# Slot tables of two routers built on TensorE instead of by scatter; load order and gate activations of two mixers

### What does this kernel compute?

```python
# router of the third block (E, K = 64, 8; CAP = 128); that of the first has 32, 4 and 512
topk_w, topk_idx = jax.lax.top_k(scores, K)
slot_expert = topk_idx.reshape(-1)
slot_token = jnp.repeat(jnp.arange(T), K)
onehot = jax.nn.one_hot(slot_expert, E, dtype=jnp.int32)
pos = (jnp.cumsum(onehot, axis=0) * onehot).sum(-1) - 1
dest = jnp.where(pos < CAP, slot_expert * CAP + pos, E * CAP)
buf = jnp.zeros((E * CAP + 1, h), xf.dtype).at[dest].set(xf[slot_token])
# mixer
delta = jax.nn.softplus(jnp.einsum('er,brl->bel', dt_proj_w, dt_lo) + dt_proj_b[None, :, None])
state = state * jnp.exp(d_t[..., None] * A) + (d_t * u_t)[..., None] * B_t[:, None, :]
y = (jnp.einsum('ben,bn->be', state, C_t) + D * u) * jax.nn.silu(z)
```

### What was edited?

The indirect DMAs are gone. A router works in two groups of eight tiles. For each of the 2 x 8 x K columns of slots, GpSimd (in the second group GpSimd and VectorE by turns) compares an iota of C places with the place of each token, and TensorE multiplies the one-hot of the expert, scaled by the token's lane and by the first token of its tile, with this one-hot of the place; 2 bf16 products for each column accumulate the whole table in one PSUM bank. VectorE copies it and one DMA stores it. The counts use broadcast operands of up to 8 tiles. The mixers load columns and input weights first, and x last (in the first mixer, no longer in the stage before it); for batches that have a successor, the gates' silus stand after component 14, behind the logarithm of the softplus, instead of after component 7. Allocation, semaphores, the steps of `choose` that only go from 4 tiles to 8, and a soft router's wrappers are left out here.

```diff
-                    with dve.Fori(0, NG // 2) as i:
-                        own.turn(i, 2 * router.STEPS)
-                        for s in range(2):
-                            router.choose(dve, own, i, s)
-                    own.turns_over(NG // 2)
+                    router.on_dve(dve, own)
...
+    TILES = 8
+    GROUPS = NT // TILES
+    RING = 16
...
+        self.lanes_of = st.sb("lanes_of", [P, self.GROUPS, PER, E], BF16)
+        self.tiles_of = st.sb("tiles_of", [P, self.GROUPS, PER, E], BF16)
+        self.at_pool = st.sb("at_pool", [P, self.RING, C], BF16)
+        self.at_dve = st.sb("at_dve", [P, PER // 2, C], BF16)
+        self.table = st.sb("table", [E, C], I32)
+        self.psR = st.ps("psR", [P, self.GROUPS, 512])
+        self.psC = st.ps("psC", [P, R, E])
+        self.psT = st.ps("psTable", [E, C])
...
+    def by_pool(self, n):
+
+        return n < self.PER or n % 2 == 0
+
+    def order_of(self, n):
+
+        if n < self.PER:
+            return n
+        return self.PER + (n - self.PER) // 2 if n % 2 == 0 else (n - self.PER) // 2
...
+    def store(self, sp):
+        sp.wait_ge(self.table_ready, 2)
+        sp.dma_start(self.g.slot_token[0:self.E * self.C].rearrange("(e c) a -> e (c a)", e=self.E), self.table[:]).then_inc(self.table_stored, 16)
+        sp.wait_ge(self.table_stored, 17)
...
     def count(self, pe, r):
 
 
+        R, E = self.TILES, self.E
         pe.wait_ge(self.mask_ready, r + 2)
-        for j in range(Q):
-            pe.matmul(self.psC[:, j, :], self.g.earlier[:], self.mask[:, j, :], start=True, stop=False)
-            for tile in range(j):
-                pe.matmul(self.psC[:, j, :], self.g.ones[:], self.mask[:, tile, :], start=False, stop=False)
-            last = pe.matmul(self.psC[:, j, :], self.g.ones[:], self.before[:], start=False, stop=True)
-        last.then_inc(self.counted, 1)
...
+        pe.matmul(self.psC[:], self.g.earlier[:], self.mask[:], start=True, stop=False, skip_group_check=True)
+        for tile in range(R - 1):
+            later = R - 1 - tile
+            pe.matmul(self.psC[:, tile + 1:R, :], self.g.ones[:], self.mask[:, tile, :].unsqueeze(1).broadcast_to([P, later, E]),
+                      start=False, stop=False, skip_group_check=True)
+        pe.matmul(self.psC[:], self.g.ones[:], self.before[:].unsqueeze(1).broadcast_to([P, R, E]),
+                  start=False, stop=True, skip_group_check=True).then_inc(self.counted, 1)
+
+    def enter(self, pe, ns):
+
+        for n in ns:
+            r, i = n // self.PER, n % self.PER
+            if i == 0:
+                pe.wait_ge(self.tokens_ready, r + 2)
+            o = self.order_of(n)
+            if self.by_pool(n):
+                pe.wait_ge(self.at_pool_ready, o + 2)
+                at = self.at_pool[:, o % self.RING, :]
+            else:
+                pe.wait_ge(self.at_dve_ready, o + 2)
+                at = self.at_dve[:, o, :]
+            pe.matmul(self.psT[:], self.lanes_of[:, r, i, :], at, start=(n == 0), stop=False)
+            pe.matmul(self.psT[:], self.tiles_of[:, r, i, :], at, start=False, stop=(n == 2 * self.PER - 1)).then_inc(self.entered, 1)
+
+    def on_pe(self, pe):
+        half = self.PER // 2
+        self.count(pe, 0)
+        self.enter(pe, range(half))
+        self.count(pe, 1)
+        self.enter(pe, range(half, 2 * self.PER))
+
+    def on_act(self, act):
+        K, R = self.K, self.TILES
+        for r in range(self.GROUPS):
+            act.wait_ge(self.clamped, r + 2)
+            act.activation(self.e_all[:], self.logits[:], ACT.Exp).then_inc(self.exps_done, 1)
+            act.activation(self.e_best[:], self.best[:], ACT.Exp).then_inc(self.exps_done, 1)
+            act.wait_ge(self.onehot_ready, r + 2)
+            act.activation(self.lanes_of[:, r, :, :], self.onehot[:], ACT.Copy, scale=self.lane[:])
+            for j in range(R):
+                ks = slice(j * K, (j + 1) * K)
+                last = act.activation(self.tiles_of[:, r, ks, :], self.onehot[:, ks, :], ACT.Copy, scale=float((r * R + j) * P))
+            last.then_inc(self.tokens_ready, 1)
...
+    def place_at(self, eng, dst, n):
+
+        return eng.tensor_scalar(dst, self.places[:], self.place[:, n // self.PER, n % self.PER:n % self.PER + 1], None, ALU.is_equal)
+
+    def on_dve(self, dve, own):
+        for r in range(self.GROUPS):
+            self.choose(dve, own, r)
+        dve.wait_ge(self.entered, 2 * self.PER + 1)
+        dve.tensor_copy(self.table[:], self.psT[:]).then_inc(self.table_ready, 1)
...
+        if r:
+            dve.wait_ge(self.tokens_ready, r + 1)
...
+        dve.tensor_reduce(self.place[:, r, :], self.masked[:], AX.X, ALU.add).then_inc(self.placed, 1)
+        dve.wait_ge(self.placed, r + 2)
+        for n in range(r * self.PER, (r + 1) * self.PER):
+            if not self.by_pool(n):
+                self.place_at(dve, self.at_dve[:, self.order_of(n), :], n).then_inc(self.at_dve_ready, 1)
...
-        with pool.Fori(0, NG // 2) as i:
-            for s in range(2):
-                pool.wait_ge(self.slots_ready, i * 2 + s + 2)
-                take_wait(pool, self.pool_tick)
-                for j in range(Q):
-                    for k in range(K):
-                        pool.indirect_dma_start(table, bass.IndirectOffsetOnAxis(ap=self.slot_i[:, s, j, k:k + 1], axis=0),
-                                                self.tok_i[:, s, j:j + 1], None).then_inc(self.scattered[s], 16)
-                pool.wait_ge(self.scattered[s], 16 * Q * K * (i + 1))
-                pool.sem_inc(self.slots_used, 1)
...
+    def on_pool(self, pool):
+
+        pool.iota(self.iota_i[:], [[1, self.E]], base=0, channel_multiplier=0).then_inc(self.iotas, 1)
+        pool.iota(self.places_i[:], [[1, self.C]], base=0, channel_multiplier=0).then_inc(self.iotas, 1)
+        pool.iota(self.lane_i[:], [[1, 1]], base=0, channel_multiplier=1).then_inc(self.iotas, 1)
+        for n in range(2 * self.PER):
+            if self.by_pool(n):
+                o = self.order_of(n)
+                if n % self.PER == 0:
+                    pool.wait_ge(self.placed, n // self.PER + 2)
+                if o >= self.RING:
+                    gone = o - self.RING
+                    pool.wait_ge(self.entered, (gone if gone < self.PER else self.PER + 2 * (gone - self.PER)) + 2)
+                self.place_at(pool, self.at_pool[:, o % self.RING, :], n).then_inc(self.at_pool_ready, 1)
...
-                for dst, src in ((w_in[:], w["in_projT"]), (w_x[:], w["x_projT"]), (w_dt[:], w["dt_projT"]), (cols[:], w["cols"])):
-                    sp.dma_start(dst, src).then_inc(weights_in, 16)
+                sp.dma_start(cols[:], w["cols"]).then_inc(cols_in, 16)
+                sp.dma_start(w_in[:], w["in_projT"]).then_inc(w_in_ready, 16)
...
                 load_context(0)
+                for dst, src in ((w_x[:], w["x_projT"]), (w_dt[:], w["dt_projT"])):
+                    sp.dma_start(dst, src).then_inc(weights_in, 16)
+                if x_in is not None:
+                    sp.dma_start(g.x[:], x_rows).then_inc(x_in, 16)
...
-                        if n == 7:
+                        if n == (14 if more else 7):
                             gates(b)
...
```

More of the change, by code:

```diff
@@ L176, in _ @@
                     sp.wait_ge(z_stored, 16 * NG + 1)
+                if router:
+                    router.store(sp)
             @block.vector
@@ L237, in _ @@
                 if router:
-                    with act.Fori(0, NG) as r:
-                        router.exponentials(act, r)
+                    router.on_act(act)
             @block.tensor
@@ L256, in _ @@
                 if router:
-                    with pe.Fori(0, NG) as r:
-                        router.count(pe, r)
+                    router.on_pe(pe)
             @block.gpsimd
@@ L262, in _ @@
                 if router:
-                    router.scatter(pool)
+                    router.on_pool(pool)
 def of_group(ap, r):
@@ L281, in __init__ @@
         self.eps = eps
-        self.STEPS = 36 if keep_overflow else 37
+        self.PER = self.TILES * K
     def allocate(self, st):
-        E, K = self.E, self.K
+        E, K, C, R, PER = self.E, self.K, self.C, self.TILES, self.PER
         self.wg = st.sb("wg", [P, KD, E])
@@ L288, in allocate @@
         self.iota_i = st.sb("iota_i", [P, E], I32)
[L289 to L303, removed]
+        self.places = st.sb("places", [P, C])
+        self.places_i = st.sb("places_i", [P, C], I32)
+        self.lane = st.sb("lane", [P, 1])
+        self.lane_i = st.sb("lane_i", [P, 1], I32)
+        self.logits = st.sb("logits", [P, R, E])
+        self.best = st.sb("best", [P, R, 8])
+        self.which = st.sb("which", [P, R, 8], U32)
+        self.e_all = st.sb("e_all", [P, R, E])
+        self.e_best = st.sb("e_best", [P, R, 8])
+        self.per_token = st.sb("per_token", [P, 5, R])
+        self.small = st.sb("small", [P, 5, R, K])
```

(105 more changed lines are left out.)

17 lines of the change are left out of this document (4 added, 13 removed).

### What does the profiler show before the change?

How to read it: one execution, slowest core, us unless ns; L and a number is a source line. 1 busy time by engine, 2 the same in 40 slices (tenths; PEclk the granted TensorE clock), 3 DMA queues, 4 the chain that set the end, 5 groups by cost and what they waited for, 6 DMA issues and landing times. The chain is left out here.

```text
span 5269.6 us, 51651 instructions
## 1 busy us (share of the span) xinstructions
PE 4149.7 (79%) x16123; PEld 2839.0 (54%) x16123; DVE 3243.8 (62%) x4371; ACT 1835.5 (35%) x3145; POOL 1974.4 (37%) x1647
## 2 busy tenths in 40 slices
PE   5778647999965787668888681399795999999698
PEld 2333246777722333256666441155574788888577
DVE  5888834555556888838566544022484777777632
ACT  3454314444303455321111220011363555555422
POOL 3555342212153555322222106411362676666100
PEclk8888858999987888869988885699997999999899
DMA  2110005555441111010010000499893222222100
GB/s 72 33 36 29 24 26 175 188 187 189 147 139 45 34 33 32 14 36 24 28 43 17 29 34 1 121 306 299 259 325 110 81 78 76 79 79 68 56 1 32
DMA packets 208487, 471.89 MB, mean 90 GB/s; under 512 B 33449, under 2 KB 35305, under 8 KB 202800
## 3 DMA queue, kind: packets, MB, share of 16 engines
q1 hardware_dynamic: 168240, 357.15, 21.2%
q0 software_dynamic: 40064, 112.46, 6.9%
HBM read 368.10 MB, written 101.41 MB: 89 GB/s over the span
## 5 line engine op out<-in xcount | busy, mean ns | idle before, releaser
L603 POOL TENSOR_TENSOR m_h<-m_du,m_b_rows 128x1024 f32<-128x1024 f32 x256 | 602.7, 2379 | 476.6 <-PE m_psY L656 314.8
L861 DVE TENSOR_TENSOR_SCAN m_h<-m_psD,m_h 128x512 f32<-128x512 f32 x512 | 587.5, 1202 | 100.4 <-ACT m_psD L772 93.1
L656 PE MATMUL m_psY<-m_h,ident 128*128 128x512 f32 x1024 | 530.4, 661 | 0.0
L772 ACT ACTIVATE m_psD<-m_delta,m_A 128x512 f32<-128x512 f32 x512 | 350.3, 690 | 462.6 <-DVE m_h L861 446.2
L656 PEld LDWEIGHTS m_psY<-m_h,ident 128*128 128x128 f32 x1024 | 205.9, 210 | 276.9 <-issue 276.9
L1016 POOL DMA_INDIRECT e_xg<-z_rows,e_idx x128 | 126.0, 984 | 484.6 <-PE e_psT L1043 388.2
L866 DVE TENSOR_TENSOR m_h<-m_h,m_psC 128x2048 f32<-128x2048 f32 x128 | 289.5, 2262 | 1.8 <-PE m_psC L651 1.8
L650 PE MATMUL m_psC<-m_c_high,m_pick 48*128 48x512 f32 x128 | 69.5, 543 | 270.1 <-DVE m_h L866 270.0
L437 POOL DMA_INDIRECT slot_token<-n_tok_i,n_slot_i x192 | 190.7, 993 | 205.4 <-DVE n_tok L405 129.6
L128 POOL TENSOR_TENSOR e_h_low<-e_hidden,e_h_high 128x512 fp32r<-128x512 f32 x64 | 92.5, 1447 | 461.8 <-ACT e_h_high L1804 461.8
L2037 PE MATMUL e_psG<-e_z_high,e_wa_high 128*128 128x512 f32 x448 | 181.5, 405 | 65.9 <-POOL e_wa_low L128 65.9
(11 more groups left out here) (422 smaller groups left out, 11015.0 us busy)
## 6 DMA issues: line engine op xcount, KB each, us to landing
m_b_rows<-m_rows_of_b SPq DMA_DIRECT2D x128, 256.0 KB, 3.2
e_wa<-in_L_ffn_w SPq DMA_DIRECT2D x32, 1024.0 KB, 6.1
slot_rows<-e_out SPq DMA_DIRECT2D x32, 1024.0 KB, 4.3
e_wa<-in_L_ffn_w_gate SPq DMA_DIRECT2D x64, 384.0 KB, 5.4
e_wa<-in_L_ffn_w_up SPq DMA_DIRECT2D x64, 384.0 KB, 6.8
e_wb<-in_L_ffn_w_down SPq DMA_DIRECT2D x64, 384.0 KB, 10.5
e_wb<-in_L_ffn_w SPq DMA_DIRECT2D x32, 512.0 KB, 6.3
slot_rows<-e_out SPq DMA_DIRECT2D x64, 256.0 KB, 10.3
```

The source lines that it names most:

```text
L603: pool.tensor_tensor(h[:, s % SLOTS, ets, :], du[:, b % 2, ets, :], b_rows[:, n % 4, :].unsqueeze(1).broadcast_to([P, 2, L]), ALU.mult).th ...
L656: last = pe.matmul(psY[:, et, :], g.ident[:], h[:, s % SLOTS, et, :], start=False, stop=(n == NS - 1), skip_group_check=True)
L772: act.activation(psD[:, k % 2, :], delta[:, b % 2, et, :], ACT.Exp, scale=A[:, et, n:n + 1]).then_inc(decayed, 1)
L861: dve.tensor_tensor_scan(row, psD[:, et % 2, :], row, 0.0, ALU.mult, ALU.add).then_inc(scanned, 1)
```

### What were the times without the change?

| what | value |
|---|---|
| median of three runs | 5272.14 us |
| the profiled execution's own time | 5271.51 us |
| its span in the profile | 5269.6 us |
| TensorE matmul busy | 4149.7 us (79%) |
| VectorE busy | 3243.8 us (62%) |
| ScalarE busy | 1835.5 us (35%) |
| GpSimd busy | 1974.4 us (37%) |
| GpSimd product of 128x1024 f32 in the mixers, one | 2379 ns |
| GpSimd select over 128x128 f32 in the first stage, one | 0.29 us |
| VectorE comparison that makes the one-hots of 4 tiles in the second router, 128x2048 f32 | 2.29 us |
| first projection of the first mixer starts, after the loads of x, weights and context | 18.52 us |

### What did the forecast say?

The prediction took GpSimd's issue of indirect DMAs, 1.27 us a column, to bound each router's end. Second router 120, first router 50, mixers 28 and start 5 made about 203 us: 5272 - 203 = 5069, predicted 5070 us, range 5025 to 5125.

### Did it help?

Change in run time: -3.0%.

The changed kernel takes 5109.45 us (median of four runs, 5107.59 to 5119.74), the kernel before in the same comparison 5269.58 us. The ratio is 0.970 (0.9678 to 0.9722): 160 us less, inside the range of 5025 to 5125 us and 39 us above the forecast of 5070 us. The profiled execution took 5109.40 us, its span is 5107.7 us.

What follows compares the result with a forecast made beforehand.

Steps and rivals of the forecast that it cites:

- The second router: Second router: one-hot comparisons replace 163 us of indirect DMAs; table, copy and store end near 3245 us, 120 us less.
- The chain of choosing: Second router: choosing for eight tiles takes about twice the four-tile steps; first places near 3184 us, second near 3223 us.
- The first router: First router: 48 GpSimd comparisons of 128x512 at about 1 us each plus a tail replace 81 us; 50 us less.
- a tail: First router: unsized remainder after the 48 comparisons, counted within the forecast of 50 us less.
- The gates of the mixers: Mixers: gates after component 14 use ScalarE's idle 10.6 us; six of eight 5.5 us blocks vanish, 33 us, summed as 28.
- TensorE's backlog of convolutions: Mixers: may take a few us of the 33 us gained from moving the gates.
- The start: Kernel start: first product no longer waits until 18.5 us for loads behind x; 5 us net, as statistics need x.
- The way to end slower: Both routers: GpSimd comparisons of 5 us or more (128x512) and over 2 us pace them, about 5300 us; slower 0.02.

### Why was the prediction right, and where it was off?

**The main cause.** The kernel is 160 us faster because the scatters are gone. In the kernel before, the slot tables were written by 192 indirect DMAs, each 0.97 us of GpSimd plus 0.30 us to the next, one behind the other at the end of both router stages. With the mixers' changes alone, and the routers as before, the kernel took 5240.40 us against 5266.04 us, so about 131 us are the routers'. Leaving out half of the scatters of the kernel before took 126.6 us away, of which 114.9 us stand between the first scatters and the loads of the two tables, 1.15 and 1.22 us for each scatter. The traces of the two kernels say the same: the first router, from the end of the mixer ahead of it to the load of its table, became 20.8 us shorter, and the second, with the end of the attention ahead of it, 115.8 us.

**The second router was right as a sum, for reasons that cancel.** Forecast were 120 us, measured 115.8. A comparison of 128x128 on GpSimd was put at 0.35 us, from a select of that size that took 0.29 us; it took 0.63 us (60.6 us for 96). So the 32 that GpSimd had left for the second group took 20 us and not 11. But from the second group's places to the load of the table it was 24.9 us, near the 22 us of the forecast, because only 5 us stood behind the comparisons where 11 had been left for it. VectorE's 32 comparisons ran at 0.21 us each (6.79 us) and TensorE kept pace. The chain of choosing, two groups 41 us apart, was read nearly rightly from the steps for four tiles (39 us).

**The first router is the step that failed most.** Forecast were 50 us less, measured 20.8. Its comparison of 128x512 was priced at 1 us from the 2379 ns of a product of 128x1024, and it took 1.59 us (76.1 us for 48): 48 x 0.59 = 28 us, about what the first router fell short by. Half of 2379 ns would have been 1.19 us already. For the rest, the product reads two tensors and writes f32, while the comparison reads one tensor and a value for each partition and writes bf16; which of these makes its element dearer (3.1 ns against 2.3 ns for a partition's element) no run here separates. The forecast's own terms do not give 50 either: 64 scatters at 1.27 us are 81 us, and 81 less 48 and a tail is at most 33. From the first scatter to the load it was 102.1 us, because GpSimd also waited 4.2 to 5.4 us ahead of each further group of 16 for landings or for VectorE, and 8 us passed behind the last one. That term was missing and made up for part of the dear comparisons. That GpSimd was the pace was shown by giving VectorE half of the columns in both groups: the table was ready 18.2 us earlier, and the kernel took 5086.31 us. The Trainium skill, "GPSIMD Engine Reference", section "Engine selection", calls one-input operations on GpSimd "roughly line-rate" and only two-input ones about two times slower than VectorE, in a row on adds, products and maxima. For the comparison of this kernel the trace does not agree: VectorE took 0.66 us for the same one, so that GpSimd is 2.4 times slower.

**The gates of the mixers gave less than half of their price.** The prediction took 5.5 us for each of six blocks, minus "a few" for TensorE's backlog of convolutions: 28 us. From the first to the last product with C the two mixers became 14.1 us shorter. Putting the gates back in the changed kernel made them 14.6 us longer, once the 5.9 us are taken off that one step more at TensorE's lower clock cost it; that whole kernel took 5128.23 us, 18.8 us more. That the block would be free behind the logarithm was right: ScalarE waits 6.35 us after it for VectorE. The stall that it had caused did vanish, 5.7 us in each batch. But TensorE had used that stall to catch up. Without it ScalarE waits 38.0 us instead of 25.9 us in the first mixer for convolutions, and in the second and third batches the two steps behind the place of the gates are 1.1 and 1.8 us longer. The first batch of a mixer kept 6.1 us of gain in these steps, the second and third 2.8 to 3.0 us each. With half of the convolution left out on TensorE, each of the six batches gained 6.0 us there. So the mechanism was named and its size was wrong: instead of some 5 us the backlog took 11 to 13 us. Another 8 us were lost in the first steps of the batches, also in the fourth batches, whose gates had not moved: there VectorE waits for TensorE, whose granted clock in the first step had a mean of 0.70 in place of 0.83, and the step takes 11.4 us in place of 9.8. No term stood for this, and why the clock rose later is open.

**The start was near its price.** Forecast were 5 us net, since x is needed by the statistics soon after; measured are 8.5 us. x arrived at 22.2 us, as late as VectorE had turned to it before, and its statistics ended at 33.2 us, when TensorE's convolutions, moved up by 8.9 us, ended at 33.4 us. So in this pair the statistics held nothing up. But the first product with C came at 87.8 and 89.8 us in the two traces with the old order of loads and at 81.2 to 83.3 us in the six with the new one, so that 8.5 us is the upper end and the means are 6.6 us apart. The second mixer's start, from its first load to its first product with C, went from 78.2 to 74.7 us, and no term stood for it.

**The sum.** Forecast were 120 + 50 + 28 + 5 = 203 us, measured 160: the first router's 29 us and the mixers' 14 us account for the miss, the rest cancels. The forecast of 5070 us was 39 us too low and inside its range. In part that is luck: by its own terms, 81 us of scatters against the 76 us that the comparisons took, the first router would have gained next to nothing, and the waits between the groups, which it did not count, brought 21 us. The way to end slower that the prediction named, comparisons of 5 us and 2 us, was not met (1.59 and 0.63 us); its own figures would have given more than its 5300 us, since 48 x 5 us are 240 us and not 190.

### What carries over to other kernels?

A row of small indirect DMAs at the end of a stage costs its issue time one by one (1.27 us each here) and the waits for landings between the groups; when the table that they write fits one PSUM bank, sums of one-hot products replace it at the price of making the one-hots. Take their price from the engine that makes them, at the same shape, with the same number of inputs and the same types: here the one-hots became the new pace at once, and the engine that was idle beside it (VectorE, 2.4 times as fast at 128x512) could take half of them, which made the first router another 18.2 us shorter. When a stall of one engine is taken away, look first at which other engine was behind and used it; the gain is what that engine's backlog leaves (here 14 of 33 us, with 11 to 13 us gone to the backlog).

### What did the runs show of the hardware that was not expected?

TensorE's clock fell to its lower level of 1.2 GHz for some 10 us in the middle of the mixers, though the profile shows TensorE busy there without a gap, and one step of VectorE (from one product with C to the next) then took 12.6 us instead of 6.66 us. The view of stretches, first the kernel before, then the changed one (stretch, length, busy us and count of TensorE, its weight loads, VectorE, ScalarE and GpSimd, granted clock as a share of 2.4 GHz, DMA share, GB/s):

```profile
463.00:472.00 9.00, 9.00 (x11) 2.57 (x10) 3.39 (x4) 5.13 (x9) 1.09 (x2) 0.51 0.08 29
```

```profile
1719.00:1728.00 9.00, 9.00 (x11) 2.85 (x10) 3.72 (x3) 4.53 (x7) 2.23 (x1) 0.50 0.08 29
```

It comes at the same component (12) but in another batch and mixer: third batch of the first mixer before, first batch of the second mixer after, twice in the kernel with the gates put back and not at all in that with the mixers' part alone. It moves 5.9 us between parts of a comparison; the 12.5 and 1.6 us that the two mixers gained are rather 6.6 and 7.5 us without it. TensorE had been busy all through the 8 us ahead of the fall as well (20.00 us busy of the 20 from 455 to 475 us). Why the clock fell is not settled.

The narrow experts' stage, whose code is the same everywhere and whose DMA share is 0.97 to 0.98, took from 379 us (with the first router's comparisons shared by VectorE) over 385 us (half of the scatters) and 399 us (before) to 401 us (the changed kernel) and 405 us (gates put back, and mixers' part alone), from the load of the table to the first row combined; in the two kernels with half of the convolution it took 402 us (gates after 14) and 387 us (gates after 7). Two rows show it, of the changed kernel from 3202.8 to 3600 us and of the kernel with the shared comparisons from 3185.8 to 3560 us:

```profile
3202.80:3600.00 397.20, 336.45 (x1156) 190.57 (x1157) 93.09 (x199) 67.41 (x135) 71.99 (x76) 0.95 0.97 288
```

```profile
3185.80:3560.00 374.20, 328.38 (x1154) 188.53 (x1155) 92.20 (x198) 66.45 (x134) 70.65 (x75) 0.96 0.98 304
```

The weights came at 288 and at 304 GB/s, at DMA shares of 0.97 and 0.98. This spread of some 25 us is larger than several of the effects studied here, so they were read at landmarks ahead of that stage. Why the rate differs between runs stays open.
